# Local attention: the softmax weighs projected values, 64 columns a head, instead of inputs with multiplied value-output weights

### Which function is being tuned?

```python
DIM, DEPTH, HEADS, DIM_HEAD, WINDOW = 128, 6, 16, 64, 32
INNER = HEADS * DIM_HEAD
...
def local_attention(q, k, v):
    b, h, n, d = q.shape
    w = WINDOW
    nw = n // w
    bq, bk, bv = (t.reshape(b, h, nw, w, d) for t in (q, k, v))
    ...
    bk2, bv2 = (look(bk), look(bv))      # the window before and this one: 2w keys
    ...
    sim = jnp.einsum('bhwie,bhwje->bhwij', bq, bk2) * QK_SCALE
    sim = jnp.where(mask, -jnp.finfo(sim.dtype).max, sim)
    attn = jax.nn.softmax(sim, -1)
    out = jnp.einsum('bhwij,bhwje->bhwie', attn, bv2)
    return out.reshape(b, h, n, d)

def attn_layer(x, Wqkv, qs, ksc, Wo):
    qkv = x @ Wqkv
    q, k, v = jnp.split(qkv, 3, -1)
    ...                                  # heads, l2norm, scales, rotary tables on q and k
    out = local_attention(q, k, v)
    out = out.transpose(0, 2, 1, 3).reshape(b, n, INNER)
    return out @ Wo
...
for i in range(DEPTH):
    x = attn_layer(shift_tokens(x), Wqkv[i], q_scale[i], k_scale[i], Wo[i]) + x
    x = ffn_layer(shift_tokens(x), ln_g[i], ln_b[i], W1[i], b1[i], W2[i], b2[i]) + x
```

### What was edited?

Each tile now projects its own values: two products of 512 columns with `wv`, copied by ScalarE to `V`, and the DMA shifts `V` (1024 columns) where it shifted `xw` (128). The weighing is done head by head, for 16 heads, four windows and two halves of the keys: 128 products with 64 columns of `V` as weights (32 rows) and 32 columns of `PT` moving. Two heads of 64 fill the 128 partitions of `zT`, which has half the columns, and the output takes 8 products with `wo` for 256 positions. The products of the weights `M`, their copies and their buffers go.

```diff
@@ -754,12 +748,6 @@
     return [(it, half, part)] if 0 <= it < NIT else []
 
 
-def next_values(T):
-
-    it, t = divmod(T, NT)
-    return (it // B + 1, it % B // 2) if t == 3 and 0 <= it < NIT and it % 2 and it // B + 1 < DEPTH else None
-
-
 def bank_uses():
 
...
@@ -783,13 +771,11 @@
             if j == 1 and ffn_at("gate", T) is not None:
                 use(g, "xn", ffn_at("gate", T))
         if 0 <= T < NTILE:
-            use(g, "x", T)
+            for i in range(2):
+                use(g, "v", T, i)
         if ffn_at("gate", T) is not None:
             for k in range(3):
                 use(g, "gate", ffn_at("gate", T), k)
-        if next_values(T):
-            for e in range(2):
-                use(g, "m", *next_values(T), e)
         for it, half, part in out_chunks(T):
             if part == 0:
...
@@ -818,9 +804,8 @@
             return keep.c.enter_context(nc.semaphore(name))
 
         wqk = always.place("wqk", [128, 2 * H * DH])
-        wvT = always.place("wvT", [128, HP, D])
-        wo = always.place("wo", [128, HP, D])
-        M = [always.place("M0", [128, H, D])]
+        wv = [always.place(f"wv{k}", [128, H * DH]) for k in range(2)]
+        wo = [always.place(f"wo{k}", [128, HP, D]) for k in range(2)]
         w1 = always.place("w1", [128, 2 * FI])
         w2 = always.place("w2", [128, len(FC), D])
...
@@ -831,11 +816,11 @@
         ident_b = always.place("ident_b", [128, 128], BF16)
 
         xs = always.place("xs", [128, 2, W + S])
-        zT = early.place("zT", [128, H, S])
+        zT = early.place("zT", [128, HP, S])
         kT = early.place("kT", [128, HP, W + S])
         P = early.place("Pl", [128, 2, H, 2 * W])
         xs2 = early.place("xs2", [128, S])
-        xw = early.place("xw", [128, 2, 2, D])
+        V = early.place("values", [128, 2, 2, H * DH])
         xnT = early.place("xnT", [128, S])
         early.at = shared.at + 4 * 2 * NT * S * 4
...
         PT = early.place("PT", [128, H, 2, W])
         xn = early.place("xn", [128, NT, D])
         hid = early.place("hid", [128, len(FC), S])
-        M.append(early.place("M1", [128, H, D]))
         y_fin = qk[:, 0].rearrange("p h d -> p (h d)").rearrange("p (t d) -> p t d", d=D)
 
         ps_g, ps_o, ps_f = keep.ps_4, keep.ps_1a, keep.ps_1b
         ps_s = keep.ps_2[:].rearrange("p e (j k) -> p e j k", j=8)
...
@@ -927,17 +910,19 @@
             def load_early(layer):
 
                 if layer == 1:
-                    sp.wait_ge(m0_taken, 1)
-                else:
-                    sp.wait_ge(g_full, gi["m", layer - 1, 1, 1] + 1)
-                load(layer, "wvT")
-                load(layer, "wo")
+                    load(1, "wv")
+                    load(1, "wo")
                 sp.wait_ge(tab_made, NT * layer)
                 load(layer, "scales")
 
+            def load_value_weights(layer):
+                sp.wait_ge(o_full, oi["attn", B * (layer - 1) - 1, 1] + 1)
+                load(layer, "wv")
+                load(layer, "wo")
+
...
                 sp.dma_start(xs2[0:64, :], x[0:64, base:base + S]).then_inc(xs2_moved, 16)
                 sp.dma_start(xs2[64:128, 1:S], x[64:128, base:base + S - 1]).then_inc(xs2_moved, 16)
 
-            def earlier_inputs(T):
-                sp.wait_ge(g_free, gi["x", T] + 1)
+            def earlier_values(T):
+                sp.wait_ge(g_free, gi["v", T, 1] + 1)
                 if T == 0:
-                    sp.wait_ge(s_init, 4)
+                    sp.wait_ge(s_init, 3)
                 if T >= 2:
                     sp.wait_ge(g_full, gi["z", T - 2, 3] + 1)
-                sp.dma_start(xw[W:128, T % 2, 0, :], xw[0:128 - W, T % 2, 1, :]).then_inc(xw_moved[T % 2], 16)
+                sp.dma_start(V[W:128, T % 2, 0, :], V[0:128 - W, T % 2, 1, :]).then_inc(v_moved[T % 2], 16)
                 if T:
-                    sp.dma_start(xw[0:W, T % 2, 0, :], xw[128 - W:128, (T - 1) % 2, 1, :]).then_inc(xw_moved[T % 2], 16)
+                    sp.dma_start(V[0:W, T % 2, 0, :], V[128 - W:128, (T - 1) % 2, 1, :]).then_inc(v_moved[T % 2], 16)
                 else:
-                    sp.dma_start(xw[0:W, 0, 0, :], xw[0:W, 0, 1, :]).then_inc(xw_moved[T % 2], 16)
+                    sp.dma_start(V[0:W, 0, 0, :], V[0:W, 0, 1, :]).then_inc(v_moved[T % 2], 16)
 
             sync_part = Kept()
...
@@ -1010,6 +995,9 @@
                 layer = T // (NT * B) + 1
                 if T % (NT * B) == NT * B - 1 and layer + 1 < DEPTH:
                     load_early(layer + 1)
+                layer = T // (NT * B) + 1
+                if T % (NT * B) == NT and 2 <= layer < DEPTH:
+                    load_value_weights(layer)
                 layer = (T - 7) // (NT * B) + 1
                 if T > 7 and (T - 7) % (NT * B) == NT * B - 1 and layer < DEPTH:
...
                     pe.wait_ge(dense.s_xF, B)
                 return ps_f
-
-            def value_weights(layer, part):
-
-                if part == 0:
-                    pe.wait_ge(ld["wvT"], 16 * (layer + 1))
-                    pe.wait_ge(ld["wo"], 16 * (layer + 1))
-                ps = [bank_g("m", layer, part, e) for e in range(2)]
-                for i in range(4):
-                    j = 4 * part + i
-                    for e in range(2):
-                        rows = slice(64 * e, 64 * e + 64)
-                        last = nc.tensor.matmul(ps[e][:, 128 * i:128 * i + 128], wvT[rows, j, :], wo[rows, j, :], start=True, stop=True)
-                        if i == 3:
-                            last.then_inc(g_full, 1)
 
             def project_qk(T, j):
...
@@ -1190,11 +1153,12 @@
                     last = nc.tensor.transpose(ps[:, 128 * i:128 * i + 128], flat[:, S * j + 128 * i:S * j + 128 * i + 128], ident[:])
                 last.then_inc(g_full, 1)
 
-            def transpose_x(T):
-
+            def project_v(T, i):
                 it, t = tile_at(T)
-                ps = bank_g("x", T)
-                nc.tensor.transpose(ps[:, 0:128], xs[:, it % 2, W + 128 * t:W + 128 * t + 128], ident[:]).then_inc(g_full, 1)
+                if i == 0 and T % (NT * B) == 0:
+                    pe.wait_ge(ld["wv"], 16 * (it // B + 1))
+                nc.tensor.matmul(bank_g("v", T, i)[:], xs[:, it % 2, W + 128 * t:W + 128 * t + 128], wv[(it // B) % 2][:, S * i:S * i + S],
+                                 start=True, stop=True).then_inc(g_full, 1)
 
             def scores(T):
...
@@ -1213,29 +1177,33 @@
                                                     kT[rows, j, k0:k0 + 2 * W], start=False, stop=True, skip_group_check=True)
                 last.then_inc(s_full, 1)
 
-            def weigh_inputs(T):
+            def weigh_values(T):
 
                 pe.wait_ge(pt_done, T + 1)
-                pe.wait_ge(g_free, gi["x", T] + 1)
-                pe.wait_ge(xw_moved[T % 2], 32 * (T // 2 + 1))
+                pe.wait_ge(g_free, gi["v", T, 1] + 1)
+                pe.wait_ge(v_moved[T % 2], 32 * (T // 2 + 1))
                 ps = [bank_g("z", T, w) for w in range(4)]
-                for half in range(2):
-                    for w in range(4):
-                        rows = slice(W * w, W * w + W)
-                        last = nc.tensor.matmul(ps[w][:], xw[rows, T % 2, half, :], PT[rows, :, half, :], start=half == 0, stop=half == 1,
-                                                tile_position=(W * w, 0))
-                        if half == 1:
-                            last.then_inc(g_full, 1)
+                for j in range(HP):
+                    for half in range(2):
+                        for e in range(2):
+                            for w in range(4):
+                                rows = slice(W * w, W * w + W)
+                                c = DH * (2 * j + e)
+                                last = nc.tensor.matmul(ps[w][DH * e:DH * e + DH, W * j:W * j + W], V[rows, T % 2, half, c:c + DH],
+                                                        PT[rows, 8 * e + j, half, :], start=j == 0 and half == 0, stop=half == 1,
+                                                        tile_position=(W * w, DH * e), skip_group_check=True)
+                                if (j, half, e) == (HP - 1, 1, 1):
+                                    last.then_inc(g_full, 1)
 
             def attention_out(it, half, part):
                 if part == 0:
                     pe.wait_ge(g_free, gi["z", NT * it + 2 * half + 1, 3] + 1)
-                    if it // B:
-                        pe.wait_ge(g_free, gi["m", it // B, 1, 1] + 1)
+                    if it % B == 0 and half == 0:
+                        pe.wait_ge(ld["wo"], 16 * (it // B + 1))
                     bank_o("attn", it, half)
-                for h in range(8 * part, 8 * part + 8):
-                    last = nc.tensor.matmul(ps_o[:, 0:256], M[(it // B) % 2][:, h, :], zT[:, h, 256 * half:256 * half + 256],
-                                            start=h == 0, stop=h == H - 1)
```

(67 more changed lines are left out.)

5 lines of the change are left out of this document (2 added, 3 removed).

### Where does the old version spend its time?

How to read it: one execution, slowest core, us unless ns; L and a number is a source line. 1 busy time by engine, 2 the same in 40 slices (tenths; PEclk the granted TensorE clock), 3 DMA queues, 4 the chain that set the end, 5 groups by cost and what they waited for, 6 DMA issues and landing times.

```text
span 1831.2 us, 49096 instructions
## 1 busy us (share of the span) xinstructions
PE 1736.3 (95%) x19999; PEld 1009.7 (55%) x20000; DVE 1684.0 (92%) x1540; ACT 1334.8 (73%) x2554; POOL 1212.4 (66%) x894
## 2 busy tenths in 40 slices
PE   7999997779999999999999999999999999999997
PEld 3233332446666656666666566666666666666665
DVE  6787886999999999999999999999999999999974
ACT  0465674767788778877887788778877887888753
POOL 3011114969698777877777877769877788777741
PEclk8699999899999999999999999999999999999999
DMA  5121211000011001110011010101100110001000
GB/s 167 53 62 46 63 39 37 7 11 16 13 48 42 17 9 33 48 42 9 18 28 47 13 43 16 28 12 49 42 16 9 32 48 16 9 18 28 14 13 24
DMA packets 61559, 58.87 MB, mean 32 GB/s; under 512 B 12912, under 2 KB 52016, under 8 KB 61344
## 3 DMA queue, kind: packets, MB, share of 16 engines
q1 hardware_dynamic: 61344, 55.83, 10.6%
HBM read 32.80 MB, written 4.39 MB: 20 GB/s over the span
## 4 chain that ended last, share of the span: by engine, by line
PE 62%; DVE 21%; ACT 6%; issue 5%; POOL 3%; DMA 1%; SPq 0%; DVEq 0%; POOLq 0%; ACTq 0%
PE ps_o L1237 11%; PE ps_g L1181 10%; PE ps_g L1225 9%; PE ps_s L1212 6%; PE ps_g L1190 4%; DVE rot L1623 4%; DVE ss L1601 4%; PE ps_g L1269 3%; PE ps_s L372 3%; PE ps_f L1283 3%; PE ps_o L389 3%; PE ps_g L367 3%; DVE ss_max L1575 2%; DVE PT L1591 2%; DVE den L1583 2%
## 5 line engine op out<-in xcount | busy, mean ns | idle before, releaser
L1058 POOL TENSOR_TENSOR rsin<-qk,scaled_tab 128x1024 f32<-128x1024 f32 x192 | 457.7, 2406 | 18.0 <-PE ps_s L372 13.5
L1181 PE MATMUL ps_g<-wqk,xs 128*128 128x512 f32 x768 | 405.0, 610 | 18.5 <-ACT qk L1405 11.0
L1237 PE MATMUL ps_o<-zT,M 128*128 128x256 f32 x1504 | 342.6, 381 | 0.0
L1452 ACT COPY zT<-ps_g 128x512 f32<-128x512 f32 x384 | 196.4, 597 | 182.2 <-PE ps_g L1225 182.2
L1237 PEld LDWEIGHTS ps_o<-zT,M 128*128 128x128 f32 x1504 | 284.8, 191 | 69.2 <-issue 33.5
L1190 PEld LDWEIGHTS ps_g<-ident,rot 128*128 128x128 f32 x1536 | 190.9, 142 | 215.6 <-issue 148.8
L1082 POOL TENSOR_TENSOR Pl<-Pl,rden_l 128x1024 f32<-128x1024 f32 x96 | 184.5, 1922 | 163.3 <-DVE rcos L1616 140.8
L1405 ACT COPY qk<-ps_g 128x512 f32<-128x512 f32 x376 | 225.3, 599 | 69.8 <-PE ps_g L1181 59.3
L1190 PE MATMUL ps_g<-ident,rot 128*128 128x128 f32 x1536 | 231.5, 274 | 10.7 <-ACT xnT L1476 10.0
L1616 DVE TENSOR_TENSOR rcos<-rcos,rsin 128x2048 f32<-128x2048 f32 x96 | 221.7, 2310 | 12.0 <-POOL rsin L1058 2.2
L1609 DVE TENSOR_TENSOR rcos<-qk,scaled_tab 128x2048 f32<-128x2048 f32 x96 | 223.8, 2331 | 9.7
(11 more groups left out here) (165 smaller groups left out, 2754.3 us busy)
## 6 DMA issues: line engine op xcount, KB each, us to landing
wqk<-in_wqk SPq DMA_DIRECT2D x24, 256.0 KB, 4.0
xs<-xF SPq DMA_DIRECT2D x168, 32.0 KB, 1.9
Q<-q_parts SPq DMA_DIRECT2D x48, 96.0 KB
K<-k_parts SPq DMA_DIRECT2D x48, 96.0 KB
xw<-xw SPq DMA_DIRECT2D x96, 48.0 KB, 1.9
wvT<-in_wvT SPq DMA_DIRECT2D x6, 512.0 KB, 3.9
wo<-in_wo SPq DMA_DIRECT2D x6, 512.0 KB, 4.5
scaled_tab<-in_tab SPq DMA_DIRECT2D x24, 128.0 KB
```

What stands on the lines that cost most here:

```text
L1058: nc.gpsimd.tensor_tensor(r4[:, :, :, e, :], n4[:, :, :, 1 - e, :], sin[:, :, :, e, :].broadcast_to([128, 2, H, DH // 2]), ALU.mult).then_ ...
L1181: nc.tensor.matmul(bank_g("qk", T, j)[:], xs[:, it % 2, W + 128 * t:W + 128 * t + 128], wqk[:, S * j:S * j + S], start=True, stop=True).th ...
L1237: last = nc.tensor.matmul(ps_o[:, 0:256], M[(it // B) % 2][:, h, :], zT[:, h, 256 * half:256 * half + 256], start=h == 0, stop=h == H - 1)
L1452: nc.scalar.copy(zT[:, :, q0:q0 + W], full_g("z", T, w)[:].rearrange("p (h q) -> p h q", h=H)).then_inc(g_free, 1)
```

### How fast was the old version?

| | |
|---|---|
| median of three runs | 1830.11 us (1827.59 to 1833.59) |
| the profiled execution's own time | 1833.0 us |
| its span in the profile | 1831.2 us |
| TensorE matmul (PE) busy | 1736.3 us, 95% |
| TensorE weight load (PEld) busy | 1009.7 us, 55% |
| VectorE (DVE) busy | 1684.0 us, 92% |
| ScalarE (ACT) busy | 1334.8 us, 73% |
| GpSimd (POOL) busy | 1212.4 us, 66% |
| chain that ended last | PE 62%, DVE 21%, ACT 6%, issue 5%, POOL 3% |

### What was predicted before the run?

TensorE was taken to set the pace, VectorE close behind. Weighing's 1.1 to 1.8 us more and -0.3 us elsewhere gave 0.8 to 1.5 us a tile, 77 to 144 us over 96 tiles, partly hidden: 1930 us, range 1855 to 2060.

### What happened to the run time?

Slower: a run takes 33.5% more time than it did.

The changed kernel takes 2441.73 us, the median of four runs (2438.23 to 2446.27), against 1828.85 us for the kernel before in the same comparison: a ratio of 1.335, interval 1.331 to 1.338. That is 613 us more, where the prediction had 100 us more.

A forecast was written before the change was run, and what follows sets the result against it.

The forecast's parts named there:

- the added time of the small products themselves: Weighing on TensorE: 256 instructions for 128 products take 3.0 to 3.7 us a tile, 1.1 to 1.8 us more.
- the scores' spacing, 11.6 to 14.4 ns a matmul: Weighing on TensorE: instructions of 32 columns go at the scores' pace for 64, as instruction and weight loading may set it.
- The forecast's bad case: Weighing on TensorE: loads of 64 columns overlap less well than the scores' and could double it, near 2080 us.
- added projections and removed output products nearly cancel on TensorE: TensorE per tile: projections add 1.7 us; a transpose (0.1), output (1.8) and multiplied weights go; together about -0.3 us.
- ScalarE hardly changes: ScalarE, with the values' projection added: its work hardly changes; no size was given.
- The direction: Whole kernel: slower by over 0.3%, chance 0.84; within 0.3%, 0.05; faster by over 0.3%, 0.11.
- the other side: Weighing: spacing follows streamed columns, 1.5 to 1.9 us, TensorE gains 0.4 us a tile, about 1800 us; faster: chance 0.11.

The follow-up runs named there:

- spread order: Changed kernel with output products between groups of 64 weighing matmuls and value projections between weighing and scores, ScalarE taking the values last: 2344.09 us, ratio 1.283.

### Why was the prediction wrong?

**The main cause.** TensorE's instructions came in too slowly. The float32 weighing is 128 products, each two loads and two matmuls, 512 instructions a tile, and 256 more for the scores follow at once. TensorE uses them up at about 5 ns each (225 loads and 225 matmuls in 2.43 us) and then stops, mostly for 1.3 to 2.4 us, at every 256th instruction, twice a tile; the profile names nothing that it waits for ("issue"). 184 of 189 such pauses end 1.2 to 1.6 us after a packet of the instruction queue has landed, and the packets start at least 3.2 us apart. With the weighing alone put back to 8 wide products, all else of the change in place, the kernel took 1854.31 us in place of 2441.73. With all 128 products kept but read as bfloat16, which halves their instructions, it took 2028.98 us, the same as with half of the float32 products left out (2022.78 us). And in the kernel before, cutting each product of the scores in two, which adds 256 instructions a tile and no columns, made 2169.52 us in place of 1826.59, with the same pause once a tile, 165 us of the 343 us more.

**Where the 613 us are.** Against the run with the wide weighing (a span of 1851.5 against 2444.4 us, 593 us), by TensorE's groups:

| | wide weighing | the change | difference, us |
|---|---|---|---|
| pauses after "issue" | 10.7 | 337.9 | +327 |
| weighing, busy | 193.6 | 310.2 | +117 |
| scores, busy | 146.9 | 219.2 | +72 |
| q and k projections, busy | 402.8 | 508.9 | +106 |
| transposes of q and k, busy | 230.8 | 268.7 | +38 |
| first feed-forward values, busy | 49.3 | 69.4 | +20 |
| waits for ScalarE and VectorE | 117 | 48 | -69 |

They sum to 611 us; the rest is overlap and small groups. The third to sixth rows, 236 us, are products that the change does not touch. Nearly all of it is the 1.2 GHz behind a pause. Up to 24 us of the scores' 72 may be the cut itself: with the weighing in bfloat16 and the clock at 1.00, scores cut by a pause took 1.07 and 0.68 us, 0.26 us more than the 1.49 us of whole ones, and here they are cut 92 times (an estimate). So the pauses cost about 327 us and the clock that they brought down some 210 to 236 us on these products; the added time of the small products themselves, for which the prediction had 106 to 173 us (1.1 to 1.8 us in 96 tiles), is at most 117 us. The remaining 26 us of the 613 are what the kernel with the wide weighing loses to the one before.

**The step that failed: the scores' spacing, 11.6 to 14.4 ns a matmul, was taken to hold for the whole weighing.** While instructions were at hand the size was right: 225 matmuls in 2.43 us are 10.8 ns each, with loads of 64 columns in place of 32. The forecast's bad case, loads that don't overlap, did not happen. It was also added up wrongly: a doubled weighing, 6.0 to 7.4 us, would have meant 2190 to 2330 us, not 2080. What failed is to carry the spacing of a run of 256 loads and matmuls over to one of 768. The weighing with its pause took 4.9 us (1416.27 to 1421.18) and 5.8 us in the next tile, where 3.0 to 3.7 us were forecast.

**How fast they come.** Worked out from the timelines: a pause ended about 3.3 us after the last block but one was used up (in the change, the 98th weighing matmul at about 1417.3 us to the end of the pause at 1420.58; with bfloat16 weighing and scores, 3.3 us again; with bfloat16 weighing alone, 3.0 us), and 3.6 to 3.8 us after the end of the pause before it (1441.86 to 1445.44, 1420.58 to 1424.41). So two blocks are at hand when wide products have given time to fill up, and a lasting supply is, by estimate, one load and matmul pair in about 28 ns (3.6 us over 128), against 10 ns from start to start at which they are used (10.8 ns with the last one's tail counted in). The Trainium skill (Runtime: NRT & Kernel Launch, "Instruction fetch mechanics") says that the stream is refilled in 16 KiB blocks of 256 instructions while the current one runs. This case agrees on the block: 44766 more instructions went with 175 more packets on the instruction queue, 256 each. The same section of the Trainium skill calls the cost of crossing a block mostly hidden, and names 2048 instructions of room for TensorE beside "only 2 cache lines" of 16 KiB. Here the measurement decides: the cost was 338 us, and the supply ran out after no more than two blocks, as the second of these figures has it.

**A term put at nothing: the clock.** The prediction has no word on it; its sum took TensorE at the speed of the profile before, with a granted clock of 1.00. Behind the pauses it was 0.50 (1.2 GHz) until wide products had run some 5 us. The Trainium skill (TensorE: Matmul & The Clock Gate, Part 1) says that recent activity of the engine releases the throttle; the trace agrees for wide products, with 0.90 within the first pause, 0.50 after it and 1.00 again at 1431.2 us. Small products as such did not lower it: it was 1.00 over 225 matmuls in a row, and over all 256 with output products spread between them in a slot with no idle time over 0.33 us. But a mix of small and output products did not raise it either: in the same spread order it stayed at 0.50 for 9 us after an idle time of 3.67 us, though TensorE was busy all along. How long a pause it takes was not settled: the clock held over one of 1.54 us with the weighing in bfloat16 and fell after one of 1.20 us in the spread order.

**Two steps about the rest: added projections and removed output products nearly cancel on TensorE, and ScalarE hardly changes.** TensorE's sum was right: with the wide weighing it was busy 32 us less than before, 29 us forecast (0.3 us in 96 tiles). The gain did not arrive: that kernel took 1.5% more. TensorE's idle time rose from 95 to 147 us, and 45.7 us of that is the value projections waiting for ScalarE to empty banks, a wait that the kernel before does not have. ScalarE's busy time did hardly change (1334.8 and 1346.9 us with the full change), but not when it gets to its work. That these waits are the whole 1.5% was not tested.

**The direction and the other side.** Slower was right, and the reason given for it, more time to issue small products, is there; but at most 117 of the 613 us are due to it, and for the rest the direction was luck. The forecast's way to a faster kernel, a spacing that follows the streamed columns, failed outright: with half of the keys left out, 128 matmuls of 32 columns took 1.49 us, and 128 of 64 columns took 1.48 us in the kernel before.

### What carries over to other kernels?

Count TensorE's instructions, not only its products: a float32 product is four. Before splitting a wide product, add up the loads and matmuls that will stand in a row with no wide product among them; with 288 in a row (8 wide products and the scores) TensorE paused in 13 of 96 tiles, 9 us in all, with 384 in about half of them, with 512 once a tile, with 768 twice, and each pause can also halve the clock for the wide products behind it. Fewer and wider products, even with more arithmetic, or a type that needs one pass, are then worth more than the flops they cost.

### What did the runs show of the hardware that was not expected?

- Pauses, mostly of 1.3 to 2.4 us, inside a stretch of equal products, at every 256th instruction. The profile names no releaser for them, only "issue": 101 times in the weighing and 92 times in the scores. The packets of the instruction queue give them away: nearly all of the pauses end 1.2 to 1.6 us after one has landed.
- The granted clock held at 1.00 over a pause of 1.5 us in one run and fell after one of 1.2 us in another; once fallen, it stayed at 0.50 through 9 us of small and output products in turn, and wide ones in a row brought it back within some 5 us (1425.03 to 1430.45 us in the changed kernel).
- Small matmuls go at the same pace with 32 columns as with 64: 1.49 and 1.48 us for 128.
- With 128 small products in bfloat16 the weighing was busy 121.0 us over the run, in float32 310.2 us.
